# A four-layer graph-attention stack: the leaky slope moved to ScalarE before one exponential, and the last block's mask kept as 8-bit data in DRAM

**Trace summary.** How to read it: one execution, slowest core, us unless ns; L and a number is a source line. 1 busy time by engine, 2 the same in 40 slices (tenths; PEclk the granted TensorE clock), 3 DMA queues, 4 the chain that set the end, 5 groups by cost and what they waited for, 6 DMA issues and landing times.

```text
span 2129.0 us, 40058 instructions
## 1 busy us (share of the span) xinstructions
PE 1932.9 (91%) x11697; PEld 1730.3 (81%) x11697; DVE 1803.3 (85%) x6335; ACT 1441.2 (68%) x2760; POOL 227.7 (11%) x200
## 2 busy tenths in 40 slices
PE   5999699999999999999999999999999677787774
PEld 5888589999999889999999888888888566676663
DVE  4778878888999898989888999999997567789997
ACT  3777566776766677676667677777776366666665
POOL 1111101011000001001100011111111100000000
PEclk8889899999999999999999999999999699989997
DMA  5566511111111211111111222222222345533332
GB/s 176 188 208 207 200 43 62 48 64 64 64 65 58 92 58 65 64 64 60 56 65 60 94 73 77 81 54 84 84 75 63 126 192 205 203 117 131 118 128 79
DMA packets 103033, 213.78 MB, mean 100 GB/s; under 512 B 7906, under 2 KB 65296, under 8 KB 102928
## 3 DMA queue, kind: packets, MB, share of 16 engines
q1 hardware_dynamic: 100624, 204.13, 25.9%
q0 software_dynamic: 2304, 8.39, 2.6%
HBM read 52.06 MB, written 16.78 MB: 32 GB/s over the span
## 4 chain that ended last, share of the span: by engine, by line
PE 61%; DVE 25%; issue 5%; ACT 3%; DMA 3%; SPq 1%; DVEq 1%; POOLq 0%; POOL 0%; ACTq 0%
PE bank L1202 10%; PE bank L1151 8%; PE bank L1153 7%; PE bank L1152 7%; PE bank L1166 6%; PE bank L1169 6%; PE bank L1168 6%; DVE stats L746 3%; PE bank L1178 3%; DVE masked L843 2%; PE bank L1264 2%; PE bank L1233 2%; DVE y L970 2%; DVE attn L883 2%; PE bank L1248 2%
## 5 line engine op out<-in xcount | busy, mean ns | idle before, releaser
L1166 PE MATMUL bank<-w_hi,act_hi 128*128 128x256 f32 x1536 | 450.6, 293 | 1.4 <-DVE act_lo L993 1.4
L1169 PE MATMUL bank<-w_hi,act_lo 128*128 128x256 f32 x1536 | 433.7, 282 | 0.0
L1168 PE MATMUL bank<-w_lo,act_hi 128*128 128x256 f32 x1536 | 432.6, 282 | 0.0
L549 ACT ACTIVATE act<-bank,vec 128x512 f32<-128x512 f32 x384 | 264.8, 690 | 234.1 <-PE bank L1153 216.4
L491 POOL TENSOR_TENSOR rstd<-var_eps,neg_half 128x4 f32<-128x4 f32 x160 | 193.3, 1208 | 1662.0 <-DVE var_eps L754 1662.0
L1151 PE MATMUL bank<-h_hi,w_hi 128*128 128x512 f32 x768 | 312.4, 407 | 17.8 <-DVE h_lo L984 10.9
L993 DVE TENSOR_TENSOR act_lo<-act,act_hi 128x512 fp32r<-128x512 f32 x384 | 257.0, 689 | 71.7 <-ACT act_hi L550 64.1
L1153 PE MATMUL bank<-h_hi,w_lo 128*128 128x512 f32 x768 | 305.4, 398 | 0.0
L1152 PE MATMUL bank<-h_lo,w_hi 128*128 128x512 f32 x768 | 305.1, 397 | 0.0
L1166 PEld LDWEIGHTS bank<-w_hi,act_hi 128*128 128x128 f32 x1536 | 290.0, 189 | 7.8 <-DVE act_lo L993 2.2
L1168 PEld LDWEIGHTS bank<-w_lo,act_hi 128*128 128x128 f32 x1536 | 289.9, 189 | 5.5
(11 more groups left out here) (101 smaller groups left out, 3412.4 us busy)
## 6 DMA issues: line engine op xcount, KB each, us to landing
x_front<-state SPq DMA_DIRECT2D x80, 512.0 KB, 3.3
x_mix<-state SPq DMA_DIRECT2D x80, 512.0 KB, 2.9
state<-y SPq DMA_DIRECT2D x56, 512.0 KB, 2.9
act<-in_adj_dram SPq DMA_DIRECT2D x32, 512.0 KB, 4.8
state<-elu_r SPq DMA_DIRECT2D x24, 512.0 KB, 2.9
x_front<-in_x_dram SPq DMA_DIRECT2D x16, 512.0 KB, 4.7
x_mix<-in_x_dram SPq DMA_DIRECT2D x16, 512.0 KB, 5.5
x_outer<-y SPq DMA_DIRECT2D x16, 512.0 KB, 4.3
```

The source lines that it names most:

```text
L549: act_e.activation(act[:, ft % 2, :], HID[ft % 4][:, :], ACT.Gelu, bias=vec[:, c:c + 1])
L1166: pe.matmul(o, act_hi[:, ft % 4, col], w2_hi[:, ft, :], start=(ft == 0 and t % 2 == 0), stop=False, skip_group_check=True)
L1168: pe.matmul(o, act_hi[:, ft % 4, col], w2_lo[:, ft, :], start=False, stop=False, skip_group_check=True)
L1169: last = pe.matmul(o, act_lo[:, ft % 4, col], w2_hi[:, ft, :], start=False, stop=(ft == FT - 1), skip_group_check=True)
```

**Old kernel.**

| what | before |
|---|---|
| median of three runs | 2127.99 us (2125.98 to 2131.23) |
| the profiled execution, its time and its span | 2130.57 us and 2129.0 us |
| TensorE busy, share of span | 1932.9 us, 91% |
| VectorE busy | 1803.3 us, 85% |
| ScalarE busy | 1441.2 us, 68% |
| 106 to 213 us (block 0): TensorE, VectorE busy of 107 us | 100.98, 85.27 |
| 320 to 900 us (feed-forward): TensorE, VectorE busy of 580 us | 575.88, 522.16 |
| 1700 to 1790 us (block 4): TensorE, VectorE busy of 90 us | 69.00, 59.41 |
| 1916 to 2022 us (block 5): TensorE, VectorE busy of 106 us | 83.41, 97.05 |
| L883, the maximum with row sums | 421 ns each, four a unit |

**Task.**

```python
def attention(x, adj, w, a1, a2, alpha):                 # first and last layer (the last keeps 16 weights a row)
    hidden = x @ w
    e = leaky_relu(hidden @ a1 + (hidden @ a2).T, negative_slope=alpha)
    e = where(adj == 0, NEG_INF, e)                       # a node without neighbours gets equal weights
    return elu(softmax(e) @ hidden)
...
for l in range(3):                                        # second layer: the mask has the diagonal added
    scores = leaky(x @ attn_w[l, :d] + (x @ attn_w[l, d:]).T + attn_b[l], 0.2)
    agg = softmax(where(mask, scores, -inf)) @ x
    h = layernorm(x + agg, g1[l], beta1[l])
    x = layernorm(h + gelu(h @ W1[l] + b1[l]) @ W2[l] + b2[l], g2[l], beta2[l])
...                                                       # third layer: attention with added diagonal, no projection
x = layernorm(x + layer(x, adj))
```

**Change tried.** The slope and the sums of the weights:

```diff
-            def exps_steep(g):
-                act_e.wait_ge(bias_ready, g + 1)
...
-                    act_e.activation(attn[:, t, :], masked[:, t, :], ACT.Exp, bias=exp_bias[:, 0, t:t + 1])
-            def exps_flat(g, mid):
-                for t in range(T):
-                    last = act_e.activation(masked[:, t, :], masked[:, t, :], ACT.Exp,
-                                            bias=exp_bias[:, 1, t:t + 1], scale=ALPHA[mid])
+            def leaky(g, par, b):
+                act_e.wait_ge(max_ready, g + 1)
+                act_e.wait_ge(s_ready, g + 1)
+                for t in range(T):
+                    last = act_e.activation(masked[:, t, :], masked[:, t, :], ACT.Prelu, bias=s_col[:, par, t:t + 1],
+                                            alpha=ALPHA[b])
+                last.then_inc(leaky_done, 1)
+            def exps(g, par):
+                act_e.wait_ge(leaky_done, g + 1)
+                act_e.wait_ge(bias_ready, g + 1)
...
+                for t in range(T):
+                    last = act_e.activation(attn[:, t, :], masked[:, t, :], ACT.Exp, bias=exp_bias[:, par, t:t + 1],
+                                            accum_out=row_sum[:, par, t:t + 1])
+                last.then_inc(exps_done, 1)
...
-            def weights(g, mid):
-                dve.wait_ge(exps_done, g + 1)
...
-                for t in range(T):
-                    last = dve.scalar_tensor_tensor(out=attn[:, t, :], in0=attn[:, t, :], scalar=1.0, in1=masked[:, t, :],
-                                                    op0=ALU.mult, op1=ALU.max, accum_out=row_sum[:, t:t + 1])
...
-                dve.reciprocal(inv_sum[:, :], row_sum[:, :]).then_inc(inv_ready, 1)
+            def take_inverse(g, par):
+                dve.wait_ge(exps_done, g + 1)
+                dve.reciprocal(inv_sum[:, par, :], row_sum[:, par, :]).then_inc(inv_ready, 1)
```

The mask of block 0 is made one step earlier (`make_mask`) and stored; block 5 reads it:

```diff
+    raw = nc.dram_tensor("raw_mask", (P, PAIRS * T, N), I8, kind="Internal").ap()
...
-                sp.dma_start(adj_mask[:, :, :], edges[:, rows(g - b * PAIRS), :]).then_inc(mask_in, 16)
+                sp.dma_start(adj_mask[:, :, :], (raw if b == TOPK else edges)[:, rows(g - b * PAIRS), :]).then_inc(mask_in, 16)
...
+                    sp.dma_start(raw[:, rows(k + 2), :], adj_mask[:, :, :]).then_inc(raw_saved, 16)
```

The order of a step of VectorE and of TensorE, and the loops:

```diff
                 if cur not in FFN and front is not None:
                     take_scores(k + 2, front, s_bank)
-                if mid == TOPK:
-                    keep_top(k + 1)
-                if mid not in FFN and front is not None and cur not in FFN:
-                    scores(k + 2, front, d_bank)
...
+                if mid not in FFN and front is not None and cur not in FFN:
+                    scores(k + 2, par, front, d_bank)
+                if mid == TOPK:
+                    keep_top(k + 1)
...
+                if block_of(k + 3, cur) == 0:
+                    make_mask(k + 3)
+                if mid is not None and cur not in FFN and mid not in FFN or mid in FFN:
+                    take_inverse(k + 1, 1 - par)
...
+                if prev in FFN and not inner:
+                    if cur not in FFN:
+                        sum_layer()
+                        moments_of_layer()
+                    if outer_unit(k - 2, cur):
+                        moments_outer(k - 2, par)
+                    end_layer()
+                elif outer_unit(k - 2, cur) and not inner:
+                    moments_outer(k - 2, par)
+                if outer_unit(k - 2, cur) and not inner:
+                    shift_outer(k - 2)
...
                     if front is not None:
                         source_target(k, g2, cur, front, s_bank)
-                        spread_target(k, g2, cur, front, d_bank)
...
                     if mid == TOPK:
                         if front is not None:
+                            spread_target(k, g2, cur, front, d_bank)
                             project(k, g2, front)
...
                     else:
                         if mid is not None:
-                            turn_attn(g)
+                            turn_attn(g, mid)
+                        if front is not None:
+                            spread_target(k, g2, cur, front, d_bank)
...
-            for k in (-2, -1):
+            for k in range(-2, UNITS):
                 straight(k)
-            for b in range(BLOCKS):
...
-                with eng.Fori(first // 2, PAIRS // 2 - 2) as half:
```

More of the change, by code:

```diff
@@ L95, in graph_stack @@
         d_sum = sb("d_sum", [P, T])
-        s_col = sb("s_col", [P, T])
+        s_col = sb("s_col", [P, 2, T])
+        sd_raw = sb("sd_raw", [P, T, 2])
+        lone = sb("lone", [P, T])
         row_max = sb("row_max", [P, T])
         z_max = sb("z_max", [P, T])
-        m_col = sb("m_col", [P, T])
         exp_bias = sb("exp_bias", [P, 2, T])
-        row_sum = sb("row_sum", [P, T])
-        inv_sum = sb("inv_sum", [P, T])
-        inv_late = sb("inv_late", [P, T])
+        row_sum = sb("row_sum", [P, 2, T])
+        inv_sum = sb("inv_sum", [P, 2, T])
         top_a = sb("top_a", [P, T, 8])
@@ L116, in graph_stack @@
         elu_e = y2
+        rest = act[:, :, :].rearrange("p a (t j) -> p (a t) j", j=N)
         layer_out = (y2, elu_r)
@@ L153, in graph_stack @@
         edges_saved = sem("edges_saved")
+        raw_saved = sem("raw_saved")
         y_saved = sem("y_saved")
@@ L168, in graph_stack @@
         z_ready = sem("z_ready")
-        m_ready = sem("m_ready")
+        lone_ready = sem("lone_ready")
+        leaky_done = sem("leaky_done")
         bias_ready = sem("bias_ready")
@@ L335, in load_mask, with load_adj @@
                     sp.wait_ge(loops_made, min(g, PAIRS))
-                sp.wait_ge(edges_saved, 16 * (g - b * PAIRS + 1))
+                    sp.wait_ge(raw_saved, 16 * min(g, PAIRS))
+                sp.wait_ge(raw_saved if b == TOPK else edges_saved, 16 * (g - b * PAIRS + 1))
                 sp.sem_inc(taken, 1)
-                sp.dma_start(adj_mask[:, :, :], edges[:, rows(g - b * PAIRS), :]).then_inc(mask_in, 16)
[L340 to L347, removed]
+                sp.dma_start(adj_mask[:, :, :], (raw if b == TOPK else edges)[:, rows(g - b * PAIRS), :]).then_inc(mask_in, 16)
+            def load_adj(g):
+                if known(g):
+                    sp.wait_ge(mask_made, g)
+                    sp.sem_inc(taken, 1)
+                sp.dma_start(adj_in, adj_t[:, rows(g), :]).then_inc(adj_loaded, 16)
             def load_x(g, b, dst, done):
@@ L396, in load_edges @@
                 b = block_of(g, near)
-                if b in PROJ:
-                    load_adj(g, b)
+                if b == 0:
+                    load_adj(g)
                 elif b is not None:
@@ L425, in step @@
                       .then_inc(wproj_in, 16)
-                if finished_late(k - 1, prev):
+                if prev in (4, 5) and finished_late(k - 1, prev):
                     store(k - 1, prev, 1 - par)
+                if front == 0:
+                    if block_of(k + 3, front) == 0:
+                        load_adj(k + 3)
+                    sp.wait_ge(mask_made, k + 3)
+                    sp.sem_inc(taken, 1)
+                    sp.dma_start(raw[:, rows(k + 2), :], adj_mask[:, :, :]).then_inc(raw_saved, 16)
                 if cur not in FFN and mid not in FFN:
                     load_front(k + 4, front)
-                if cur not in FFN and front not in FFN and front is not None:
+                if cur not in FFN and (front in (4, 5) or k_is(k, PAIRS - 3)):
                     load_edges(k + 3, front)
@@ L435, in step @@
                     sp.dma_start(edges[:, rows(k + 2), :], loop_mask[:, :, :]).then_inc(edges_saved, 16)
+                if prev == 0 and finished_late(k - 1, prev):
+                    store(k - 1, prev, 1 - par)
                 if cur not in FFN and mid is not None:
@@ L518, in step @@
                         .then_inc(bb_ready, 1)
+                if cur is not None and cur not in FFN:
+                    if known(k):
+                        pool.wait_ge(normed[0], k)
+                    rsqrt(0, k)
                 if prev in FFN:
@@ L525, in step @@
                     rsqrt(2, n)
[L526 to L529, removed]
                 if mid in FFN:
@@ L557, in exps_steep, with turned, elu_part @@
                     act_e.wait_ge(attn_turned, 2 * g)
+                if known(g, 2):
+                    act_e.wait_ge(inv_ready, g - 1)
                 for t in range(T):
-                    act_e.activation(attn[:, t, :], masked[:, t, :], ACT.Exp, bias=exp_bias[:, 0, t:t + 1])
-            def exps_flat(g, mid):
-                for t in range(T):
-                    last = act_e.activation(masked[:, t, :], masked[:, t, :], ACT.Exp,
-                                            bias=exp_bias[:, 1, t:t + 1], scale=ALPHA[mid])
-                last.then_inc(exps_done, 1)
-            def elu_part(dst, func, done):
```

(140 more changed lines are left out.)

30 lines of the change are left out of this document (4 added, 26 removed).

**Predicted.** TensorE was taken to fill the feed-forward blocks, most of the span, so the outcome is decided outside them, by rings in blocks 4 and 5. 3 + 9 + 15 - 8 - 6 = 13 us less: 2115 us, range 2085 to 2136.

**Outcome.** Run time went up by 0.86%.

| what | before | after |
|---|---|---|
| median time | 2127.78 us (four runs) | 2146.39 us (2143.20 to 2150.56, four runs) |
| ratio, with its 95% interval | | 1.0086 [1.0069, 1.0103] |
| the profiled execution, its time and its span | 2130.57 and 2129.0 us | 2150.56 and 2148.8 us |
| mean granted clock of TensorE | 0.951 | 0.942 |

A forecast was written before the change was run, and what follows sets the result against it.

The forecast's parts named there:

- Feed-forward blocks: The three feed-forward blocks: TensorE fills them, so VectorE's lost maximum buys almost nothing, 3 us less.
- Block 5: Scores of unit k+2 ahead of the selection of k+1 close a ring of 16.9 us: +8 us over 14 units.
- The ring: Block 5: selection, turning, mixing, products, spreading and scores wait on each other in a circle, 16.9 us a unit.
- the sum: Block 5's period: turning to products 6.8, taking scores and spreading 1.1, scores 2.1, selection 6.4, extras 0.5: 16.9 us.
- Block 4: Also a ring; turning between products and spreading adds 0.9 us against 0.5 saved: +6 us over 14 units.
- Block 0: TensorE busy 94% of a steady stretch; wait for d_sum filled and mask early, 0.6 us a unit: -9 us.
- Behind the third layer: After the third feed-forward layer: three units at 16 to 19 us come near 10.5, attention path first: -15 us.
- The way to the other side: Strongest case against: the two rings cost twice as much and the layer's end gives only 5 us: 2139 us.
- both rings: The circles of waiting work in blocks 4 and 5, forecast to cost 6 and 8 us.
- the layer's end: Behind the third feed-forward layer: forecast 15 us less, only 5 in the adverse case since its norms still run.
- five terms: Feed-forward blocks 3, block 0 9 and third layer's end 15 us less; block 5 8 and block 4 6 more.

**Why the prediction was wrong.**

The main cause: in blocks 4 and 5 the change put work between two pieces that wait for each other (VectorE's selection in block 5, the turning of the weights in block 4), and TensorE then did its mixing, which is in that ring, in part at half its clock. Turning to products took 8 to 9.1 us for 6.8 in block 5, and mixing 5.1 to 6.8 us for 3.7 in block 4. With only the selection put back ahead of the scores the kernel took 2092.3 us, with only the idle time filled by dummy products 2097.2, and with both new orders undone 2078.2, against 2146.4 for the change and 2127.8 before.

- *Feed-forward blocks, 3 us less, since TensorE fills them.* Right in that hardly anything changed: 2.3 us less, where runs with the same code there differ by 2.0.
- *Block 5: scores ahead of the selection close a ring of 16.9 us a unit against 16.3, so 8 us are lost.* This is the step that failed. The ring is real, and at full clock its period is what was summed: 16.9 us with the gaps filled, and the pieces are those of the sum (turning to products 6.8 us, taking the scores and spreading 1.3, scores 2.2, selection 6.5 in one unit). So that number is no luck, and by itself the ring costs 4.8 us (the 16.3 was one period; before, they alternated between 16.3 and 17.0). But the sum took turning and mixing at the durations of the kernel before, at a clock of 1.0. In the ring TensorE waits 5 us for the selection, and the work behind this ran in part at the lower clock: turning to products took 8 to 9.1 us for 6.8, the period 18.2 or 19.4 us. That is 22.6 us, which went when the gaps were filled. The clock of the whole block was low before too (0.90, now 0.88), but then it slowed mostly the projection, while VectorE, busy 97 of 106 us, set the period. Block 5 lost 27.4 us over 15 periods. With the selection put back ahead of the scores it took 52 us less, 14.7 us a unit.
- *Block 4: turning in front of the spreading costs 0.9 us less 0.5 saved, 6 us in all.* The same failure, larger. With the gap filled the period is 10.6 us, against 10.5 before and 10.1 with the old order; two units of a run without filling, before the clock fell, took 10.6 and 10.9 as well. Else it is 12.0 to 13.6 in the changed kernel, with a mixing of 5.1 to 6.8 us for 3.7. Block 4 lost 19.4 us although its first units gained.
- *Block 0: 0.6 us a unit, 9 us.* Mis-sized the other way. It gained 24.8 us, with a period of 10.8 us for about 13. The prediction took TensorE's 94% busy time as nearly all that could be had, but part of it was at the lower clock: projections took up to 5.3 us, where all take 3.62 now. The clock in a stretch of 107 us was 0.90 before, 0.93 with only the old order of turning and spreading put back, and is 0.99 in the changed kernel. Putting that order back cost 16.4 us of the gain. The other 8.4 come of the rest of the change, not taken apart further.
- *Behind the third layer: 15 us less.* Half of it came: 7.3 us over the first four periods. TensorE is still busy only 27.6 of 40 us there, at a clock of 0.62. That the layer's sum and norms, which still have to run, hold it up is likely but was not tested.
- *The way to the other side: both rings cost twice as much and the layer's end gives 5 us, 2139 us.* The right way and too small. Over its steady units block 4 lost about 27 us (19.4 and the 7.3 of its start), block 5 27.4: 54 us where 14 were forecast.

So three of five terms were off for one reason: durations of TensorE's rows were carried over as if the clock under them would stay. The profile before showed that it need not: in the stretch behind the third layer the clock was 0.59 where TensorE was busy half of the time.

**What to carry to other kernels.**

Before changing the order of work in a kernel that overlaps several units, write down the ring that passes through the engines once a unit, and ask which engine will idle in it; the price of TensorE's idle time can be the wait and a slower piece of work behind it, and in this case the second was the larger (22.6 us of 27.4 in block 5). Look where the slow stretch lies, and not only at the mean clock. Work taken off a busy engine is worth only what the chain that sets the period lets through: here the whole change, with 167 us less of VectorE, bought 50 us with the old orders and cost 19 with the new ones. A cheap test of how much of a loss is clock is to fill the gap with products that nobody reads; here one run told waiting from the lower clock.

**What the hardware showed that was not expected.**

Filling idle time with useless matrix products made the changed kernel 49 us faster (2146.4 to 2097.2 us). With only the selection put back ahead of the scores, the untouched code of block 4 ran at both levels behind the same gap of 2.36 us: 3.69 us of mixing in one unit, 6.74 two units later. And a short wait can go with a low stretch too: in block 0, with a wait of only 0.26 us a unit before the spreading product, the mean granted clock of a stretch of 107 us was 0.93 and periods were 11.2 or 12.9 us, where without it the clock was 0.99 and every period 10.8. Whether that comes of the wait or of the order of the products around it was not tried, nor whether filled gaps would gain anything with the old orders.

The slope costs ScalarE what the second exponential did: 503 ns for 128x256 against 498 in block 4 of the kernel before, with no table load between it and the exponential. The row sum adds a read of the accumulator of 187 ns to each exponential; as it overlaps the next one in part, four exponentials with their sums take 2.08 us for 1.71. Two rows of block 4 of the changed kernel (busy us, mean ns):

```profile
L557 ACT ACTIVATE masked<-masked,s_col 128x256 f32<-128x256 f32 x28 | 11.9, 503 | 0.0
...
L570 ACT ACTIVATION_READ_ACCUMULATOR attn<-masked,exp_bias 128x1 f32 x28 | 5.2, 187 | 0.0
```

The Trainium skill, "ScalarE activation tables: per-element evaluation and per-set limits", says that the accumulator output works the same whichever table is read and that with the same operands an instruction costs the same. The trace agrees for the time of the activation: the exponential takes 496 ns with the sum, and took 496 without it in the kernel before. The read behind it is a row of its own.
